# Chunked delta-rule attention with a mixture of experts: Q spread by selecting matmuls, two levels of K and Q sums on TensorE, for tiles 0 to 4

## The edit

Three things are changed, and the order of all engines' instructions (PLAN) is new.

For tiles 0 to 4 Q is no longer sent by DMA (K still is, so each transfer is half as large). Eight matmuls against `sel` (one selecting matrix for each row of a head, made on ScalarE at the start) write Q, spread over the head's partitions, into two halves of PSUM bank 2, which they fill one after the other, and VectorE multiplies each half with b (`dve_m`, two instructions of 128x512) in place of GpSimd's one of 128x1024 (`pool_m`).

For the same tiles the sums of K and Q at levels 1 and 2 are 3 and 5 matmuls with the identity that accumulate in PSUM, and a copy by ScalarE (`act_kq1`, `act_kq2`), in place of one VectorE `tensor_reduce` each.

At the start 26 matmuls of the identity with itself (`pe_warm`) write to a part of bank 2 that nobody reads: 10 ahead of the first products of the modulation, 16 behind them and ahead of the first tile.

```diff
+
+SPREAD, SUMMED = 5, 5
 ROOT_STEPS, COLUMN_STEPS, TUNED = 9, 7, 0.703952253
...
+    "act_sel": [5.49, 5.75, 6.02, 6.28, 6.55, 6.81, 7.08, 7.34],
...
+    "act_kq1": [33.51, 40.72, 52.11, 62.74, 77.93],
...
+    "act_kq2": [40.03, 51.42, 58.68, 69.76, 85.54],
...
-    "dve_kq1": [32.29, 38.94, 44.82, 66.02, 75.57, 99.16, 109.77, 130.53],
...
+    "dve_kq1": [95.23, 108.44, 127.23],
...
-    "dve_kq2": [37.44, 44.07, 54.96, 72.57, 82.52, 103.55, 117.6, 140.25],
...
+    "dve_kq2": [100.07, 120.18, 138.07],
...
+    "dve_m": [41.31, 43.44, 51.5, 57.13, 62.03, 65.44, 77.62, 82.2, 89.93, 92.6],
...
+    "pe_kq1": [32.43, 39.84, 51.23, 61.86, 77.39],
...
+    "pe_kq2": [38.71, 50.1, 57.36, 68.44, 85.17],
...
+    "pe_sel": [40.53, 42.34, 51.92, 55.99, 60.96, 64.34, 76.22, 81.02, 88.76, 91.5],
...
+    "pe_warm": [5.17, 6.05, 6.94, 7.83, 8.72, 10.97, 11.41, 11.85, 12.3, 12.74, 13.19, 13.63, 14.07],
...
-    "pe_front": [17.61, 24.93, 28.77, 33.3, 38.22, 45.65, 59.48, 82.9],
...
+    "pe_front": [18.51, 25.55, 29.38, 34.28, 43.25, 69.57, 78.3, 95.8],
...
-    "pool_m": [44.44, 51.84, 63.39, 84.89, 90.66, 112.16, 126.41, 153.36],
...
+    "pool_m": [108.15, 129.08, 148.2],
...
+PARTS = {"act_sel": K, "pe_sel": 2, "dve_m": 2, "pe_warm": 13, "dve_move": C, "dve_add": C,
...
...
+FIRST = {"pe_sel": 0, "dve_m": 0, "pe_kq1": 0, "pe_kq2": 0, "act_kq1": 0, "act_kq2": 0}
...
         eye_k = sb("eye_k", [128, K])
+        sel = sb("sel", [128, K, 128])
         iota_i = sb("iota_i", [128, EXPERTS], mybir.dt.int32)
         iota_f = sb("iota_f", [128, EXPERTS])
 
@@ -362,6 +377,7 @@
         ps_sums = bank[1]
         ps_m, ps_u = ps_sums[:, 0:N], ps_sums[:, N:2 * N]
         ps_p = bank[6]
+        ps_pulled = bank[2]
         ps_late = bank[4]
         ps_mod, ps_gates, ps_mod_late = bank[5][:, 0:2], bank[6], bank[6][:, 256:258]
         root_x = {done: bank[7][:, RING * K + 64 * i:RING * K + 64 * (i + 1)].rearrange("p (x n) -> p x n", x=4)
@@ -391,6 +407,9 @@
         def ps_kq(t):
             return bank[5 if is_own(t) else 5 + t % 2]
 
+        def ps_new(t):
+            return ps_kq(t)[:, 0:N]
+
         S = {}
 
         def ev(name):
...
@@ -490,10 +509,12 @@
                 if step == "sp_send":
 
                     sp.wait_ge(ev("kq_new2"), t + 1)
-                    wait(sp, "m_mul", t - 1)
+                    if t >= SPREAD + 2:
+                        wait(sp, "m_mul", t - 1)
                     wait(sp, "u_mul", t - 1)
+                    at = N if t < SPREAD else 0
                     for row in range(K):
-                        sp.dma_start(ops[t % 2][row:128:K, :, :], send[t % SENDS][:, Q0:Q0 + 2 * N]).then_inc(ev(f"sent{t % 2}"), 16)
+                        sp.dma_start(ops[t % 2][row:128:K, :, at:], send[t % SENDS][:, Q0 + at:Q0 + 2 * N]).then_inc(ev(f"sent{t % 2}"), 16)
                 if step == "sp_send_m":
                     sp.wait_ge(ev("m_ready"), t + 1)
                     wait(sp, "p_new2", own(t) + 1)
@@ -537,6 +558,12 @@
                     for n_, m in enumerate((2, 5)):
                         last = mm(ps_gates[:, n_ * 128:(n_ + 1) * 128], bc(cond_act[:, 0:1], [128, 128]), wmod[:, m * 128:(m + 1) * 128])
                     last.then_inc(ev("gates_mm"), 1)
+                if step == "pe_warm":
+
+                    if part == 0:
+                        pe.wait_ge(ev("pconst"), 1)
+                    for _ in range(2):
+                        mm(bank[2][:, 384:512], ident[:, :], ident[:, :])
                 if step == "pe_turn":
                     if t == 0:
                         pe.wait_ge(ev("pconst"), 1)
@@ -583,6 +610,10 @@
                 for l in range(LEVELS):
                     n_ = N * 2 ** l
                     if step == f"pe_sq{l}":
+                        if l == 0:
+                            wait(pe, "kq_new2", t if is_own(t) else t - 1)
+                        elif t < SUMMED:
+                            pe.wait_ge(ev(f"kq_new{l - 1}"), t + 1)
                         pe.wait_ge(ev(f"mul_q{l}"), 2 * (t + 1))
                         if l == 0:
                             if t < 2:
@@ -594,6 +625,8 @@
                             pe.wait_ge(ev(f"rank_kq{l - 1}"), (t + 1) * RANKS[l - 1])
                         mm(ps_kq(t)[:, 0:n_], ones_hd[:, :], mul[l][:, 0, :, :].rearrange("p x n -> p (x n)")).then_inc(ev(f"sum_q{l}"), 1)
                     if step == f"pe_sp{l}":
+                        if l == 0:
+                            pe.wait_ge(ev("kq_new2"), PRE)
                         pe.wait_ge(ev(f"mul_p{l}"), 2 * (own(t) + 1))
                         if l == 0:
                             if t == PRE:
@@ -604,6 +637,24 @@
                             pe.wait_ge(ev(f"rank_p{l - 1}"), own(t) + 1)
                             pe.wait_ge(ev(f"gv{l - 1}"), (own(t) + 1) * (2 if l == 2 else 1))
                         mm(ps_p[:, 0:n_], ones_hd[:, :], mul[l][:, 1, :, :].rearrange("p x n -> p (x n)")).then_inc(ev(f"sum_p{l}"), 1)
+                if step == "pe_sel":
+                    if t == 0:
+                        pe.wait_ge(ev("sel_ready"), K)
+                    pe.wait_ge(ev("kq_new2"), t + 1)
+                    if part == 0:
+                        wait(pe, "m_mul", t)
+                    else:
+                        pe.wait_ge(ev("m_half"), t + 1)
+                    for i in range(K // 2):
+                        last = mm(ps_pulled[:, i * N:(i + 1) * N], sel[:, part * K // 2 + i, :], region(t, Q0))
+                    last.then_inc(ev("m_pulled"), 1)
+                for l in (1, 2):
+                    if step == f"pe_kq{l}":
+                        pe.wait_ge(ev(f"rank_kq{l}"), (t + 1) * RANKS[l])
+                        pe.wait_ge(ev(f"dec_kq{l}"), t + 1)
+                        for i in range(2 ** l + 1):
+                            last = mm(ps_new(t), ident[:, :], terms_kq[l][:, :, :, i], start=i == 0, stop=i == 2 ** l)
+                        last.then_inc(ev(f"kq_summed{l}"), 1)
                 if step == "pe_m":
                     pe.wait_ge(ev("m_diag"), t + 1)
                     pe.wait_ge(ev("m_mul"), t + 1)
@@ -659,6 +710,8 @@
                     mm(ps_turn, rt_w[:, own(t), :], ident[:, :]).then_inc(ev("rt_turned"), 1)
                 if step == "pe_hidden":
                     n_ = own(t) * (EXPERTS + 1) + part
+                    if n_ == 2:
+                        pe.wait_ge(ev("m_mul"), SPREAD)
                     if n_ == 0:
                         pe.wait_ge(ev("w1_loaded"), 16)
                         pe.wait_ge(ev("b_ready"), TILES)
@@ -689,6 +742,10 @@
             act.dma_start(wmod[:, 0:256], wmod_d[:, 0:256]).then_inc(ev("mod_loaded"), 16)
             act.dma_start(wmod[:, 256:768], wmod_d[:, 256:768]).then_inc(ev("mod_rest_loaded"), 16)
             for step, t, part in steps("act"):
+                if step == "act_sel":
+                    if part == 0:
+                        act.wait_ge(ev("eye_ready"), 1)
+                    act.activation(sel[:, part, :], ones_hd[:, :], ACT.Copy, scale=eye_k[:, part:part + 1]).then_inc(ev("sel_ready"), 1)
                 if step == "act_mix":
                     if part == 0:
                         act.wait_ge(ev("w_loaded"), 32)
@@ -756,6 +813,12 @@
                     if t >= SENDS:
                         act.wait_ge(ev(f"m_sent{t % 2}"), 16 * K * ((t - SENDS) // 2 + 1))
                     act.activation(region(t, M0), ps_m, ACT.Copy).then_inc(ev("m_ready"), 1)
+                for l in (1, 2):
+                    if step == f"act_kq{l}":
+                        act.wait_ge(ev(f"kq_summed{l}"), t + 1)
+                        wait(act, f"mul_p{l}", 2 * (own(t) + 1))
+                        wait(act, f"rank_p{l - 1}", own(t) + 1)
+                        act.activation(right_left(t, l), ps_new(t).rearrange("p (x g i) -> p x g i", x=2, i=2 ** l), ACT.Copy).then_inc(ev(f"kq_new{l}"), 1)
                 if step == "act_u":
                     act.wait_ge(ev("u_summed"), t + 1)
                     wait(act, "state_ready", (t - 1) * C)
@@ -1155,6 +1218,16 @@
                         dve.wait_ge(ev(f"dec_p{l}"), m + 1)
                         to = halves(region(t, P0), l)[1]
                         dve.tensor_reduce(to, terms_p[l][:, :, :].rearrange("p (g i) s -> p g i s", i=h), AX.X, ALU.add).then_inc(ev(f"p_new{l}"), 1)
+                if step == "dve_m":
+                    dve.wait_ge(ev("m_pulled"), 2 * t + part + 1)
+                    if part == 0:
+                        wait(dve, "m_summed", t)
+                        dve.wait_ge(ev("b_dec2"), t + 1)
+                    some = slice(part * K // 2, (part + 1) * K // 2)
+                    pushed = bc(region(t, B0).rearrange("p (c l o) -> p l c o", l=L, o=1), [128, L, C, K // 2])
+                    pulled = ps_pulled.rearrange("p (k c l) -> p l c k", c=C, l=L)
```

(208 more changed lines are left out.)

10 lines of the change are left out of this document (2 added, 8 removed), and 103 rows, old and new, of the table PLAN.

## What the kernel has to compute

```python
h = layernorm(x) * (1 + ca) + sa
r, w, k, v, a, b, g = the seven projections of x + (prev - x) * mix       # f32, D = 128, 16 heads of K = 8
w = -softplus(w); k = tanh(k); a, b = l2norm per head; g = sigmoid(g)
def step(S, ins):                                   # S: 8 x 8 for each head, 1024 steps
    Sa = einsum('bhvk,bhk->bhv', S, a_t)
    S = S * exp(w_t)[:, :, None, :] + Sa[..., None] * b_t[:, :, None, :] + v_t[..., None] * k_t[:, :, None, :]
    o = einsum('bhvk,bhk->bhv', S, r_t)
    return S, o
x = x + ga * ((groupnorm(o) * gn_w + gn_b) * g @ W_o.T + b_o)
h = layernorm(x) * (1 + cb) + sb
gates = softmax(router(h)); top 2 of 8, their weights through softmax again
x = x + gb * (shared(h) + sum_e weight_e * expert_e(h))    # each: silu(h @ W1 + b1) @ W2 + b2, hidden 512
```

## The kernel as it stood

| what | before |
|---|---|
| profiled execution, its own time | 233.46 us |
| its span, slowest core (all cores) | 231.7 us (224.8 to 231.7) |
| PE / DVE / POOL / ACT busy | 184.6 / 162.9 / 124.3 / 76.7 us |
| first product of the scan (L1171) starts | 62.3 us |
| first expert result is used (L1289) | 153.6 us |
| PE, DVE, POOL busy in 30 to 60 us | 27.3, 17.5, 24.8 us |
| PE, DVE, POOL busy in 70 to 100 us | 20.0, 27.5, 29.4 us |
| PE, DVE, POOL busy in 110 to 140 us, granted clock | 21.8, 25.7, 29.4 us; 0.67, 0.69, 0.66 |
| chain that ended last, by engine | it begins at 144.7 us; PE 25% of the span, all else 13% |

### Profiler output for the unedited kernel

The page is one execution under the profiler, slowest core; times in us unless marked ns, Lnnn a source line. Parts: engine busy times, 40 slices in busy tenths (PEclk is TensorE's granted clock), DMA queues, the critical chain, the costliest instruction groups (busy, mean ns, idle before and its releaser), DMA issues. The chain is left out here.

```text
span 231.7 us, 4612 instructions; the slowest of 8 cores (224.8 to 231.7 us)
## 1 busy us (share of the span) xinstructions
PE 184.6 (80%) x1276; PEld 161.7 (70%) x1276; DVE 162.9 (70%) x752; ACT 76.7 (33%) x271; POOL 124.3 (54%) x221
## 2 busy tenths in 40 slices
...
GB/s 142 146 277 286 253 0 4 136 138 130 122 161 46 91 184 70 146 59 172 106 87 24 202 140 0 73 204 90 4 157 37 0 3 11 3 1 11 4 0 11
DMA packets 21817, 21.62 MB, mean 93 GB/s; under 512 B 2720, under 2 KB 21152, under 8 KB 21536
## 3 DMA queue, kind: packets, MB, share of 16 engines
...
## 5 line engine op out<-in xcount | busy, mean ns | idle before, releaser
L796 ACT ACTIVATE late<-bank,vec 128x128 f32<-128x128 f32 x144 | 40.8, 370 | 20.2 <-PE bank L514 20.1
L514 PE MATMUL bank<-w,late 128*128 128x128 f32 x288 | 37.7, 278 | 1.7 <-ACT late L796 1.5
L514 PE MATMUL bank<-mul,ones_hd 128*128 128x128 f32 (+2 forms) x72 | 29.0, 500 | 11.5 <-POOL mul L862 6.3
L514 PE MATMUL bank<-late,w 128*128 128x128 f32 x288 | 37.0, 277 | 0.5 <-DVE x_tok L1289 0.5
L514 PEld LDWEIGHTS bank<-w,late 128*128 128x128 f32 x288 | 34.4, 192 | 3.0 <-ACT late L796 3.0
L514 PEld LDWEIGHTS bank<-late,w 128*128 128x128 f32 x288 | 34.2, 192 | 0.7 <-DVE x_tok L1289 0.7
L1171 DVE TENSOR_TENSOR terms<-bank,moves 128x64 f32<-128x64 f32 x128 | 28.3, 221 | 6.7 <-DMA moves<-send 4.5
L1178 DVE TENSOR_REDUCE bank<-terms 128x8 f32<-128x72 f32 x128 | 29.7, 232 | 2.3
L955 POOL TENSOR_TENSOR o_terms<-state_own,moves 128x512 f32<-128x512 f32 x8 | 12.2, 1528 | 27.8 <-DVE state_own L1184 27.8
L514 PEld LDWEIGHTS bank<-mul,ones_hd 128*128 128x128 f32 x72 | 12.2, 211 | 19.5 <-POOL mul L862 8.6
L514 PE MATMUL bank<-h,w_prev 128*128 128x128 f32 x96 | 22.0, 315 | 3.1 <-ACT h L711 1.4
...
## 6 DMA issues: line engine op xcount, KB each, us to landing
...
```

The source lines that it names most:

```text
L514: return pe.matmul(out, lhs_t, rhs, start=start, stop=stop)
L796: act.activation(hid[n_ % 2][:, m, :], ps_ffn[n_ % 3][:, m * N:(m + 1) * N], ACT.Silu, bias=vec[:, BE1 + part * HB + m:BE1 + part * HB + m ...
```

## Timing with the edit

The kernel now needs 2.0% more time.

The kernel after takes 238.3 us, the median of 4 runs (236.4 to 249.9), against 233.0 us; the ratio is 1.0195 with a 95% interval of 1.011 to 1.028. So it is slower, by one to three per cent, and the prediction had it faster. Of the four runs the highest, 249.9 us, was taken with one die at a lower clock and is not in the ratio.

What follows compares the result with a forecast made beforehand. Bounds: a TensorE chain to the scan at 62.3 us, nearly full VectorE and GpSimd to about 144, then TensorE's experts. 4 us of a 5 us earlier scan reach them: 233.2 - 4 = 229.2; forecast 229.0 us, range 224.0 to 234.5.

Steps and rivals of the forecast that it cites:

- The 16 added matmuls of a tile cost 0.225 us each, 18 us in all, in stretches where TensorE has room: TensorE, middle stretch: 16 matmuls for each of five tiles, 18 us at 0.225, though each level's chain grows.
- The rival that was named as the strongest: 18 us on TensorE delay each tile's merging, scan starves for m, experts 3 us later, 236 us; slower overall 0.11.
- The warm-up gives 4 us back: Front: 26 matmuls fill TensorE's idle time, so 20 projections of tiles 0 and 1 run at 0.225, not 0.43 us.
- The scan starts 5 us earlier, and 4 of these reach the experts: Front to experts: of an earlier scan start of 5 us, 4 expected to reach the start of the experts.
- VectorE gains nothing: Middle, VectorE: gives up reductions of some 6.5 us, takes ten products from PSUM, 7 us; nothing gained.
- The time behind the start of the experts does not change: Expert matmuls to the end: TensorE never pauses, nothing changed there; the end moves by what the experts' start moves.

## Review

### Why the prediction was wrong

The change made the kernel slower by 2% (238.3 against 233.0 us). The main cause is the way in which the new matmuls for the K and Q sums read. Each of them takes every third or every fifth float of the terms that it adds up, and so the records of these matmuls (two for each) start 0.173 or 0.230 us apart and not 0.112. That is 6 records x 0.061 + 10 x 0.118 = 1.5 us for a tile, 7.7 us for five, on an engine that then has no gap from 50 to 100 us. With the terms laid out so that the same matmuls read contiguously, and nothing else changed, the kernel took 234.1 us, 1.004 times the kernel before (0.999 to 1.009), though VectorE paid up to 190 ns more for each of its writes of the terms. With these sums back on VectorE, and the rest of the change kept, it took 232.6 us, 1.000 times (0.996 to 1.004). So at most a small part of the loss comes from having the sums on TensorE at all.

The Trainium skill, page "SBUF — State Buffer", section "Door 1: The DMA port swizzle", states that SBUF is read in lines of 16 bytes and that each access to another line costs extra. The trace agrees in direction: the stride of 20 bytes, a new line for every float, has 0.230 us a record; the stride of 12 bytes, three lines for four floats, has 0.173; neighbours have 0.112. The same section goes on: "So how far you can stride for free depends on dtype: 4 fp32". Here a stride of three f32 was not free, 0.173 us for 0.112, and the measurement decides. That the lines are the reason is not shown by any run; the cost of each stride is.

How it became time: the late sums of a tile hold up its whole tree, as TensorE works in order. On core 4, the slowest, the sums of K and Q of tile 2 end at 63.9 us, and SyncE, which sends K of tile 2 ahead of m of tile 1, is held by them. TensorE's sums and the queue of SyncE in the kernel after (start, duration, records or issues):

```profile
61.40 2.54 PE L535 MATMUL bank<-terms_kq,ident 128*128 128x128 f32 x10
...
59.98 9.33 SPq L517 DMA_DIRECT2D ops<-send  x9
69.36 8.93 SPq L525 DMA_DIRECT2D moves<-send  x13
```

The queue in the kernel before, and with the sums read contiguously:

```profile
60.54 5.06 SPq L496 DMA_DIRECT2D ops<-send  x8
65.90 9.43 SPq L504 DMA_DIRECT2D moves<-send  x9
```

```profile
59.77 6.77 SPq L517 DMA_DIRECT2D ops<-send  x9
66.58 10.71 SPq L525 DMA_DIRECT2D moves<-send  x16
```

Of the nine issues in 9.33 us the first is the last one of tile 1; the eight of tile 2 begin at 64.29 us in the kernel after, at 61.50 with the contiguous reading, and at 60.54 before. m of tile 1 is summed at 66.4 us in the kernel after, and its sending starts only at 69.4; before, it was summed at 65.6 and sent from 65.9. The scan of tile 1 starts 7 to 8 us behind the first of these sends in each of the kernels: at 73.9 us before, 76.7 after, 74.2 with the contiguous reading. VectorE's waits between 40 and 80 us in the kernel after:

```profile
DVE m_terms L1229 <- PE bank L535: 5.5, 4, 3.0
DVE terms L1244 <- DMA moves<-send: 4.1, 1, 4.1
DVE terms_kq L1186 <- PE bank L535: 4.0, 1, 4.0
```

(Line and releaser: us in total, times, longest.) With the contiguous reading the first wait is 2.8 us, the second 3.7, and the third is still 4.0.

In the median of the cores the scan of tile 1 starts 5.1 us later than before, and of this 3.6 is left at the output of tile 4.

Point by point:

- *The 16 added matmuls of a tile cost 0.225 us each, 18 us in all, in stretches where TensorE has room.* This is the step that failed, in both halves. Half of them cost 0.35 to 0.46 us, about 26 us in all; and the room was read from one stretch, 6.04 us of 10 at 80 us. In 30 to 60 us TensorE had been busy for 27.3 of 30, and the new order also moves projections of tiles 5 and 6 out of 40 to 70 and into 70 to 100 us. The first half counts for more: with the contiguous reading TensorE is still busy for 48 to 49 us of the 50 from 50 to 100 us, and the kernel takes 234.1 us. The rival that was named as the strongest, a tree held up by TensorE and a scan that starves for m, is what came: the experts start 5.8 us later where it said 3, and the time is 238.3 us where it said 236.
- *The warm-up gives 4 us back.* Mis-sized: without the warm-up matmuls the scan started 2.5 us later and the kernel took 239.9 us; the end moved by 1.3 us. The 4 us were 20 projections at 0.43 us, read from core 4. On cores 1, 2, 3, 5 and 6 of the kernel before only the ten of tile 0 ran so slowly; those of tile 1 were 0.22 us apart without any warm-up. And the warm-up did not hold everywhere. On core 4 its last 16 matmuls ran 0.23 us apart up to 13.7 us; then TensorE waited, the granted clock was near 0.5 at 17 to 20.5 and at 24 to 27.4 us, and seven of the ten first projections still ran 0.43 us apart. Cores 1, 2 and 6 look the same, cores 3 and 7 have one such stretch, and cores 0 and 5 have none. The scan starts at 58.5 to 58.7 us on the four cores with two low stretches, and at 56.6 to 57.3 on the others. Core 4 of the kernel after, with PE's busy time and the clock:

```profile
17.00:20.50 3.50, 3.07 (x14) 0.53 1.06 327
20.50:24.00 3.50, 1.98 (x15) 0.98 1.00 313
24.00:27.40 3.40, 3.40 (x17) 0.50 0.34 102
```

- *The scan starts 5 us earlier, and 4 of these reach the experts.* The start came 2.1 us earlier, and 4.6 with the sums read contiguously, so the front was nearly right but for the cost of the sums. That the lead reaches the experts failed. Even with the contiguous reading tile 1's scan starts 2.0 us behind the old time, the output of tile 4 is 0.8 us ahead of it, and the experts start 1.4 us behind it. A lead of tile 0 is worth nothing if tile 1's m has none.
- *VectorE gains nothing.* Right: ten products of 684 ns, for reductions of about the same sum; 1.2 us less in all. GpSimd's 12.8 us were gone too, and brought nothing that can be seen: with GpSimd relieved and the sums on VectorE the time was 1.000 times that before.
- *The time behind the start of the experts does not change.* Right: 85.4 us before, 85.9 after.

What is not settled: from the output of tile 4 to the first expert matmul 2.2 us more are lost, and with the contiguous reading this loss stays (17.1 us in both, 14.9 before). The root of the group norm, a chain of short VectorE steps, takes 4.18 us for 2.25, with steps of tile 5's scan and of late trees between its own. Moving the scan steps out of it left 3.84 us, and the time at 239.4 us; the late tree steps were not moved. Whether sending tile 1's m ahead of tile 2's K would keep the early start was not tried; on core 4 m waits 2.6 us in that queue. And the two parts of the change put one by one into the old order gave 242.0 and 244.7 us, worse than together in the new one (238.3), though the first of them had the sums of three tiles only: there the order seems to cost, and what the spreading alone costs in an order of its own isn't known.
